# A two-layer attention and expert kernel: stacks filled by transfers within SBUF, and the expert product moved

### What does this kernel compute?

```python
x = x + _L0_xattn_ref(_layernorm(x), ctx, ctx)      # 8 heads of 16 rows, softmax over 256
x = x + _L0_ffn_ref(_layernorm(x), ...)             # the expert layer:
    S = softmax(xf @ router_w + router_b)
    G, idx = top_k(S.T, 128)                        # 128 tokens for each expert
    out = einsum('ekh,hd->ekd', xf[idx], expert_w) + expert_b
    y = zeros.at[idx].add(G[..., None] * out)
x = x + _L1_xattn_ref(_layernorm(x), ctx, mask)
x = x + _L1_ffn_ref(_layernorm(x), ...)             # top half of the tokens by score, gelu
```

### What was edited?

The parts are no longer written to DRAM. Each unit has a buffer with all six part rows per token row, held twice (one for odd and one for even units): ScalarE and GpSimd make three parts of keys and of queries as before, and VectorE copies the ones that stand several times. Sixteen transfers per unit, one per head for keys and for queries, carry them from 16 partitions to the 96 partitions of the stack, within SBUF. For the first unit TensorE waits for two heads at a time. The order of the first loads changes: GpSimd splits unit 1, unit 2's input is loaded after unit 1's stacks, constants and masks are made inside the loop, and the small weights come later. The expert product loses the matmul that added the bias (GpSimd adds it afterwards), is spread over four banks, and is split into halves: the products of batches 0 to 7, and part of 8 and 9, are placed among the last batches' work, and the rest goes one half between two digits. Several small tiles now share memory with tiles that are no longer needed; this is not shown.

```diff
+        q_parts = sb("q_parts", [P, 2, 6, 2 * D], BF16)
...
+        k_parts = sb("k_parts", [P, 2, 6, 2 * D], BF16)
...
+        yw_bank = score_bank + scoret_bank
...
+        K_SLOTS, Q_SLOTS = (0, 3, 5), (0, 1, 2)
+
+        def head_signal(u, h):
+
+            return first_loaded[h // 2] if u == 0 else slot_loaded[u % SLOTS]
+
+        def wait_unit(eng, u):
+
+            if u == 0:
+                for semaphore in first_loaded:
+                    eng.wait_ge(semaphore, 64)
+            else:
+                eng.wait_ge(slot_loaded[u % SLOTS], 32 * NH * (u // SLOTS + (1 if u % SLOTS else 0)))
...
-            def write_k_parts(u):
-                wait_apart(sp, s["k_split"], u + 1)
-                for part in range(3):
-                    sp.dma_start(k_parts_dram[u, 2 - part].rearrange("d h n -> h d n"),
-                                 k_parts[:, part, :]).then_inc(s["parts_written"], 16)
...
-                for first, rows in ((0, 3 * C), (3 * C, 2 * C), (5 * C, C)):
-                    sp.dma_start(k_to[first:first + rows], k_rows[3 * C - rows:3 * C]).then_inc(s["stacks_loaded"], 16)
-                    sp.dma_start(q_to[first:first + rows], q_rows[0:rows]).then_inc(s["stacks_loaded"], 16)
...
+            def load_keys(u, heads):
+                if heads[0] == 0:
+                    wait_apart(sp, s["k_split"], u + 1)
+                    wait_apart(sp, s["k_copied"], 2 * u + 2)
+                    if u >= SLOTS:
+                        wait_apart(sp, s["scorest_ready"], STEPS * (u - SLOTS + 1))
+                for h in heads:
+                    sp.dma_start(k_stack[0:QROWS, u % SLOTS, h].rearrange("p b n -> p (b n)"),
+                                 k_parts[h * C:(h + 1) * C, u % 2]).then_inc(head_signal(u, h), 16)
+
+            def load_queries(u, heads):
+                if heads[0] == 0:
+                    wait_apart(sp, s["q_split"], u + 1)
+                    wait_apart(sp, s["q_copied"], 2 * u + 2)
+                for h in heads:
+                    sp.dma_start(q_stack[0:QROWS, u % SLOTS, h].rearrange("p b n -> p (b n)"),
+                                 q_parts[h * C:(h + 1) * C, u % 2]).then_inc(head_signal(u, h), 16)
...
-            write_k_parts(0)
-            write_q_parts(0)
-            load_stacks(0)
+            load_keys(0, range(0, 8))
+            load_queries(0, range(0, 8))
+            load_keys(1, range(0, 8))
+            load_queries(1, range(0, 2))
+            load_neg_rows(0)
+            load_queries(1, range(2, 8))
             load_in(2)
-            write_k_parts(1)
-            write_q_parts(1)
-            sp.dma_start(mask_u8[:, :, :], mask.rearrange("(a b) m -> a b m", a=1).to_broadcast([P, NB, P])).then_inc(s["mask_loaded"], 16)
-            load_stacks(1)
             load_in(3)
-            load_neg_rows(0)
 
             for b in range(NB - 1):
                 u, second = b // 2, b % 2 == 1
-                if not second and 2 <= u + 2 < NU:
-                    write_k_parts(u + 2)
-                    write_q_parts(u + 2)
+                more = not second and u + 2 < NU
+                if more:
+                    load_keys(u + 2, range(0, 4))
                 load_neg_rows(b + 1)
-                if b == 0:
-                    load_small()
-                if not second and u + 2 < NU:
-                    load_stacks(u + 2)
+                if more:
+                    load_keys(u + 2, range(4, 8))
+                    load_queries(u + 2, range(0, 8))
                 if second and u + 4 < NU:
                     load_in(u + 4)
+                if b == 1:
+                    load_router()
+                if b == 3:
+                    sp.dma_start(mask_u8[:, :, :], mask.rearrange("(a b) m -> a b m", a=1).to_broadcast([P, NB, P])).then_inc(s["mask_loaded"], 16)
+                if b == 5:
+                    load_small()
...
             root_q(0)
+            rest_k(1)
+            low_k(1)
             root_q(1)
+            rest_q(1)
+            low_q(1)
+            pool.memset(values[:, NB // 2:NB, :, :, C:2 * C].rearrange("p b k h c -> p (b k h) c"), 1.0).then_inc(s["values_ones"], 1)
             rest_k(2)
...
+            i = (NB - 1) % 2
+            inverse_root(rstd[:, i:i + 1], mv[:, i, 1:2], var_eps[:, i:i + 1], 1.0, "stats1", "var1", "root1", NB - 1)
+            pool.wait_ge(s["w_small"], 16 * 6)
+            for t in range(NU):
+                wait_apart(pool, s["yw_done"], t + 1)
+                pool.tensor_tensor(y[:, 2 * t:2 * t + 2, :], y[:, 2 * t:2 * t + 2, :],
+                                   eb_rows[:, 0:D].unsqueeze(1).to_broadcast([P, 2, D]), ALU.add).then_inc(s["yb_done"], 1)
...
+            def copy_keys(u):
                 dve.wait_ge(s["k_high"], u + 1)
-                dve.tensor_tensor(k_rest[:, :], ctx[:, 2 * u:2 * u + 2, :].rearrange("p b n -> p (b n)"), high,
-                                  ALU.subtract).then_inc(s["k_rest"], 1)
+                dve.tensor_copy(k_parts[:, u % 2, 1:3, :], k_parts[:, u % 2, 0:1, :].to_broadcast([P, 2, 2 * D])).then_inc(s["k_copied"], 1)
+                dve.wait_ge(s["k_mid"], u + 1)
+                dve.tensor_copy(k_parts[:, u % 2, 4, :], k_parts[:, u % 2, 3, :]).then_inc(s["k_copied"], 1)
+
+            def copy_queries(u):
+                dve.wait_ge(s["q_high"], u + 1)
+                dve.tensor_copy(q_parts[:, u % 2, 3:6:2, :], q_parts[:, u % 2, 0:1, :].to_broadcast([P, 2, 2 * D])).then_inc(s["q_copied"], 1)
...
             stats_q(0)
-            split_first(0)
+            dve.wait_ge(s["k_high"], 1)
+            dve.tensor_tensor(k_rest[:, :], ctx[:, 0:2, :].rearrange("p b n -> p (b n)"), k_parts[:, 0, 0, :],
+                              ALU.subtract).then_inc(s["k_rest"], 1)
+            scale_first(0)
+            dve.wait_ge(s["k_mid"], 1)
+            dve.tensor_tensor(k_parts[:, 0, 5, :], k_rest[:, :], k_parts[:, 0, 3, :], ALU.subtract).then_inc(s["k_split"], 1)
+            copy_keys(0)
+            dve.wait_ge(s["q_high"], 1)
+            dve.tensor_tensor(q_rest[:, :], qn[:, :, :].rearrange("p b n -> p (b n)"), q_parts[:, 0, 0, :],
+                              ALU.subtract).then_inc(s["q_rest"], 1)
             stats_q(1)
-            split_first(1)
...
+            copy_queries(0)
+            dve.wait_ge(s["q_mid"], 1)
+            dve.tensor_tensor(q_parts[:, 0, 2, :], q_rest[:, :], q_parts[:, 0, 1, :], ALU.subtract).then_inc(s["q_split"], 1)
+            copy_keys(1)
+            scale_first(1)
...
-            dve.memset(values[:, :, :, :, C:2 * C].rearrange("p b k h c -> p (b k h) c"), 1.0)
             for b in range(2):
                 for h in range(NH):
                     maximum(b, h)
+                    if b == 0 and h == 3:
+                        copy_queries(1)
                 negate(b)
+            copy_keys(2)
+            stats_q(2)
             for p in range(NB + 3):
-                if p + 2 < NB:
-                    for h in range(4):
+                v = (p + 4) // 2 if p % 2 == 0 else (p + 5) // 2
+                for h in range(4):
+                    if p + 2 < NB:
                         maximum(p + 2, h)
+                    if h == 1 and v < NU:
+                        if p % 2 == 0:
+                            copy_queries(v)
...
+                if p == 5:
+                    constants()
+                if p == 7:
+                    masks()
...
+                if p - 2 == NB - 1:
+                    i = (NB - 1) % 2
+                    dve.wait_ge(s["root1"], NB)
+                    dve.tensor_scalar(xn[:, i, :], xs[:, NB - 1, :], mv[:, i, 0:1], rstd[:, i:i + 1],
+                                      ALU.subtract, ALU.mult).then_inc(s["xn_ready"], 1)
...
             high_k(0)
+            high_k(1)
             mid_k(0)
             high_q(0)
             mid_q(0)
+            mid_k(1)
             take_vt(0)
-            high_k(1)
-            mid_k(1)
             high_q(1)
             mid_q(1)
+            copy_neg(0)
             high_k(2)
             mid_k(2)
             high_q(2)
             mid_q(2)
-            copy_neg(0)
+            def take_y(t):
+                act.wait_ge(s["yw_ready"], t + 1)
+                act.copy(y[:, 2 * t:2 * t + 2, :].rearrange("p b n -> p (b n)"), yw_bank[t % 4][:, :]).then_inc(s["yw_done"], 1)
...
+                if p == NB:
+                    take_y(0)
                 if 0 <= p - 2 < NB:
                     take_xnt(p - 2)
-
+                if p == NB:
+                    take_y(1)
+
+            take_y(2)
             act.wait_ge(s["sh_exp"], 1)
             act.activation(logits[:, :, :], logits[:, :, :], ACT.Exp).then_inc(s["sh_exp"], 1)
-            for t in range(NU):
-                act.wait_ge(s["yw_ready"], t + 1)
-                act.copy(y[:, 2 * t:2 * t + 2, :].rearrange("p b n -> p (b n)"), scoret_bank[t % 2][:, :]).then_inc(s["yw_done"], 1)
+            for t in range(3, NU):
+                take_y(t)
...
```

(168 more changed lines are left out.)

52 lines of the change are left out of this document (7 added, 45 removed).

### What did one profiled run look like?

The page is one execution under the profiler, slowest core; times in us unless marked ns, Lnnn a source line. Parts: engine busy times, 40 slices in busy tenths (PEclk is TensorE's granted clock), DMA queues, the critical chain, the costliest instruction groups (busy, mean ns, idle before and its releaser), DMA issues.

```text
span 400.3 us, 6984 instructions
## 1 busy us (share of the span) xinstructions
PE 310.3 (78%) x2064; PEld 208.3 (52%) x2064; DVE 263.3 (66%) x894; ACT 169.0 (42%) x389; POOL 115.7 (29%) x202
## 2 busy tenths in 40 slices
PE   1012894688988888989967799982589999999995
PEld 0000252355555555655544355541369898888884
DVE  4418866494978787887234666666577888878531
ACT  4201264374766767766830011010124456744631
POOL 1005253073747474231231000001124342243200
PEclk9999999596899999999995555555558999999999
DMA  3698539683848582900060000000000000000001
GB/s 112 152 197 176 120 104 158 164 156 109 158 133 152 141 159 83 158 3 3 3 210 0 0 2 0 0 0 1 0 0 3 2 26 26 26 26 1 26 28 52
DMA packets 19742, 28.74 MB, mean 72 GB/s; under 512 B 3538, under 2 KB 17794, under 8 KB 18178
## 3 DMA queue, kind: packets, MB, share of 16 engines
q1 hardware_dynamic: 19714, 28.40, 31.5%
HBM read 19.82 MB, written 8.39 MB: 70 GB/s over the span
## 4 chain that ended last, share of the span: by engine, by line
PE 37%; POOL 15%; DVE 15%; issue 14%; DMA 9%; SPq 4%; ACT 3%; POOLq 1%; DVEq 1%; ACTq 0%
PE scoret_bank L1003 8%; PE scoret_bank L1004 5%; POOL rstd L331 4%; POOL xn L349 4%; PE score_bank L912 4%; DMA q_stack<-q_parts_dram 3%; DMA xs<-in_x_dram 3%; PE pv_bank L938 3%; PE scoret_bank L924 3%; PE rows_bank L1161 3%; DMA q_parts_dram<-q_parts 2%; POOL var_eps L329 2%; DVE row_max L480 2%; PE score_bank L1142 2%; PE turned_bank L1079 2%
## 5 line engine op out<-in xcount | busy, mean ns | idle before, releaser
L480 DVE TENSOR_REDUCE row_max<-score_bank 128x2 f32<-128x512 f32 x128 | 83.4, 686 | 29.3 <-PE score_bank L912 27.5
L761 ACT ACTIVATE probs<-scoret_bank 128x512 f32<-128x512 f32 x128 | 72.9, 597 | 43.8 <-PE scoret_bank L924 42.3
L912 PE MATMUL score_bank<-k_stack,q_stack 96*128 96x256 bf16 x256 | 56.7, 310 | 42.1 <-DMA q_stack<-q_parts_dram 30.0
L912 PEld LDWEIGHTS score_bank<-k_stack,q_stack 96*128 96x128 bf16 x256 | 22.0, 108 | 66.4 <-DMA q_stack<-q_parts_dram 30.9
L924 PE MATMUL scoret_bank<-q_stack,k_stack 98*128 98x256 bf16 x256 | 52.4, 291 | 1.2 <-ACT probs L761 0.8
L329 POOL TENSOR_SCALAR var_eps<-mv 128x1 f32<-128x1 f32 x48 | 9.1, 190 | 134.3 <-DVE mv L628 91.6
L938 PE MATMUL pv_bank<-probs,values 128*32 128x256 f32 x512 | 37.2, 412 | 0.0
L1003 PE MATMUL scoret_bank<-wr_moving,xnt_all 128*128 128x256 f32 x64 | 32.9, 669 | 0.0
L924 PEld LDWEIGHTS scoret_bank<-q_stack,k_stack 98*128 98x128 bf16 x256 | 25.4, 105 | 9.9 <-ACT probs L761 4.3
L1161 PE MATMUL rows_bank<-k_stack,probs 128*128 128x256 f32 x128 | 29.4, 382 | 0.0
L331 POOL TENSOR_TENSOR rstd<-var_eps,minus_half 128x1 f32<-128x1 f32 x48 | 26.6, 553 | 8.8 <-POOL var_eps L329 8.8
(11 more groups left out here) (185 smaller groups left out, 587.2 us busy)
## 6 DMA issues: line engine op xcount, KB each, us to landing
k_parts_dram<-k_parts SPq DMA_DIRECT2D x24, 128.0 KB
q_parts_dram<-q_parts SPq DMA_DIRECT2D x24, 128.0 KB
k_stack<-k_parts_dram SPq DMA_DIRECT2D x8, 384.0 KB, 4.9
q_stack<-q_parts_dram SPq DMA_DIRECT2D x8, 384.0 KB, 6.7
ctx<-in_ctx_dram SPq DMA_DIRECT2D x8, 256.0 KB, 3.8
xs<-in_x_dram SPq DMA_DIRECT2D x8, 256.0 KB, 4.4
k_stack<-k_parts_dram SPq DMA_DIRECT2D x8, 256.0 KB, 7.4
q_stack<-q_parts_dram SPq DMA_DIRECT2D x8, 256.0 KB, 8.5
```

What stands on the lines that cost most here:

```text
L480: dve.tensor_reduce(row_max[:, b % 2, :, h], score_bank[step % 2][:, :].rearrange("p (m n) -> p m n", m=2), AX.X, ALU.max).then_inc(s["max ...
L761: act.activation(probs[:, t % 8, :], scoret_bank[t % 2][:, :], ACT.Exp).then_inc(s["exp_done"], 1)
L912: ins = pe.matmul(score_bank[step % 2][:, m * D:(m + 1) * D], q_stack[0:QROWS, slot, h, i, m * P:(m + 1) * P], k_stack[0:QROWS, slot, h, i ...
```

### How fast was the old version?

| | before |
|---|---|
| time, median of 3 runs | 401.83 us (401.2 to 404.6) |
| profiled execution, its own time | 402.07 us |
| span of the profiled execution | 400.3 us |
| mean granted clock of TensorE | 0.854 |
| busy: TensorE, VectorE, ScalarE, GpSimd | 310.3, 263.3, 169.0, 115.7 us |

### Did it help?

The edit saved 2.7% of the run time.

| | time, us | before beside it, us | ratio, 95% interval |
|---|---|---|---|
| the changed kernel, first measurement | 390.56 (390.18 to 392.15) | 401.51 | 0.9725 [0.9675, 0.9775] |
| the changed kernel, on another chip | 389.57 (387.28 to 391.29) | 403.62 | 0.9657 [0.9570, 0.9744] |

What follows compares the result with a forecast made beforehand. Bounds: DRAM round trips at the start and in each pair, busy TensorE and VectorE later, the expert product between digits. Minus 8, 3 and 12, plus 1, sum to minus 22 us: 380 us, range 367 to 392.

Steps and rivals of the forecast that it cites:

- the loop: Later pairs of batches: without the DRAM trip, 19.55 us towards 17.2, against added VectorE copies; minus 3 us over five pairs.
- the search: Threshold search: bias product goes, half a product fits under VectorE's counting; a digit at 2.3 us, minus 12 us.
- The start: Kernel start: first scores 8 to 10 us earlier, but first exponential and loop about where they were, near 48 us.
- The stall of 13.86 us before unit 2: TensorE standing before unit 2: this wait mostly goes, minus 8 us.
- The copies: In the loop: six more VectorE part copies per unit, 3,072 elements, at most 4.1 us, half if narrow data go faster.
- The tail: Last two batches: about nine expert products move into their waits, two bare ones go; plus 1 us.
- The way to slower: Each pair waits for sixteen small transfers per unit from one queue; 410 us; chance of slower 0.05.

### Why the forecast held in direction and range, and was twice too large in its sum

The forecast was 380 us, in a range of 367 to 392 us, 22 us less than before; measured were 390.56 us, 11 us less. The direction was right for the reason given, but that the time lies within the range, 1.4 us below its upper end, owes much to the range's width: the loop missed its term by 10.5 us and the search by 3.5 us.

The main cause of the gain is the expert product in the threshold search. Between two digits it had taken 1.92 + 1.15 us of TensorE's time on the path; now half a product, without the bias matmul, fits under VectorE's counting, and a digit falls from 3.18 to 2.28 us. With the product alone changed, the kernel before fell by 9.1 us (403.62 to 394.56 us); with the old product put back, the changed kernel took 399.77 us (on a chip where the kernel before took 405.89 us) instead of 390.56 us. Everything else in the change together is worth a few us: 2.7 by the traces, 5.0 between two kernels on one chip. The runs told below with their difference from 390.56 us were made on another chip, and these differences are good to a few us.

No run separates the two sides of that cure, leaving out the bias matmul and cutting the product in two. A whole product without the bias matmul takes 1.92 us and the sum of the counts on TensorE 0.12 us, together 2.04 us, less than the 2.28 us of a digit; so, as an estimate from these rows, leaving out the bias matmul may have been enough.

- The start, forecast to bring the first scores 8 to 10 us earlier and the loop no earlier: right but for 0.4 us. First scores came at 19.36 us instead of 26.94 us, 7.6 us earlier, the first exponential at 48.85 us instead of 48.29 us, since ScalarE still finishes unit 2's parts ahead of it.
- The stall of 13.86 us before unit 2, forecast as minus 8 us: it went, and the stage up to iteration 2 is 10.3 us shorter.
- The loop, forecast as minus 3 us over five pairs: this step failed. Iterations 2 to 10 are 7.5 us longer. The forecast counted the copies and said that constants and masks move in too, but it gave these no price of their own. They sit on VectorE between row maxima for 3.5 us and 4 us, TensorE stands, and its clock falls behind the gap: of two levels, 1.2 and 2.4 GHz, the lower is granted for part of the next stretch (mean 0.84 of full speed), and one group of 16 matmuls takes 1.87 us instead of 1.00 us. Two iterations grow from about 9.4 to 14.3 and 14.6 us. With the constants made in a wait of the start and the masks in the last iterations, they took 10.0 and 11.4 us, and the kernel 382.82 us, 7.7 us less. Iterations 2 to 10 then took 81.8 us in the profiled execution (the slowest of four), against 81.4 us in the kernel before: the forecast 3 us did not come there either. Iteration 9, which has neither constants nor masks, also took 11.4 us at a granted clock of 0.85 in the changed kernel.
- The copies, forecast at 2 to 4 us per unit: 1,024 elements took 0.42 us and 512 mostly 0.29 to 0.48 us, 1.26 us of the path per unit, less than the forecast's lower figure. Without them from unit 2 on the kernel took 384.68 us, 5.9 us less. Of the 4.8 us that iterations 2 to 10 were shorter, 3.8 us are in iterations 7 and 9; in iteration 9 the granted clock was 1.00 instead of 0.85. So part of this gain came with a higher clock, and how much of it is the copies' own time stays open.
- The search, forecast as minus 12 us with digits of 2.3 us: the mechanism was right and the size too large, 8.5 us. The half product fits as forecast; what the forecast put at nothing is GpSimd's addition. Eleven digits take 2.2 to 2.6 us; the other four take 3.1 to 3.5 us, because GpSimd's bias addition of 1.26 us holds a one-column operation of VectorE for 1.18 us instead of 0.15 us. Without the addition the kernel took 384.88 us, and the 15 digits 34.3 us instead of 38.2 us, so the addition costs 3.9 us there, more than the 3.5 us that the forecast was too large by. Why it holds VectorE the Trainium skill states in "SBUF — State Buffer", section "Who interferes with whom": a VectorE operation with two SBUF inputs and a GpSimd operation that reads SBUF exclude each other, and the later one waits until the earlier one ends. The trace agrees: the held operation has two SBUF inputs, and it ends at 223.33 us, when the addition (222.05 us, 1.26 us long) ends.
- The tail, forecast as plus 1 us: plus 0.7 us to the last router product, and 2.1 us less in the softmax, which lost the mask pass and the two bare products but has two operations held by GpSimd's addition (0.84 and 1.42 us; 0.43 and 0.42 us without it).
- The way to slower, that one queue could not issue sixteen small transfers per unit in time: it did not happen. A transfer mostly takes 0.60 to 0.65 us to issue, 16 of them some 10 us of the 16 to 24 us that a pair of batches lasts, and no wait for a transfer is among the longest of iterations 3 to 9.

Still open: how much of the smaller part is the stacks' own, whether halving the product was needed, and why the lower clock also appears in the loop where constants and masks are elsewhere. With these moved, two of four executions took 380.5 us with a mean clock of 0.900, and two 385 to 386 us at 0.882 and 0.885.

### What carries over to other kernels?

Work that is moved out of an idle start into a loop has to be priced where it lands: on the engine that ends the loop's waits, 3.5 us of small operations made their iteration nearly 5 us longer, with the slower matmuls behind the gap. An addition given to an idle GpSimd is not free while VectorE runs a chain of short operations beside it; put it where VectorE isn't on the path, or on another engine (no run here tried either; leaving it out brought 5.7 us). A product that fills a wait only helps if it is shorter than the wait, so take away what makes it longer than the gap.

### What did the runs show of the hardware that was not expected?

- Through the whole search the granted clock is 0.50, the level of 1.2 GHz, although TensorE was busy 44.30 of 46 us before the change, and it is 0.50 again at 16.60 of 38.5 us after.
- A transfer of 96 KB from 16 to 96 partitions within SBUF took 2.7 us from issue to landing, and it takes the queue as long to issue (0.60 us) as one of 128 KB to DRAM had taken (0.58 to 0.61 us, medians of queries and keys).
- GpSimd's addition, 1.26 us long, held a VectorE operation of one element per partition (1.18 us instead of 0.15 us) about as long as one of 256 (1.42 us instead of 0.42 us).
- An operation that reads one tensor and one number per partition was slow beside GpSimd as well: the first of the constants took 0.89 us in the loop, beside a subtraction on GpSimd (99.13 us, 1.16 us long), and 0.25 us at the start of the kernel before. What held it no run tried; if it was GpSimd, 0.6 of the 3.5 us of the constants come from where they were put.
